# Cross-attention with scores in row tiles, the mask as a product, and norms applied on GpSimd

## What was changed

Four heads of every eight dimensions become one row tile of 32 partitions, and a score bank now holds one row tile of all four sequences. The mask is a bf16 product with a doubled identity that opens each bank. VectorE takes maxima from the bank and subtracts them; the scale moves into the exponent. Probabilities stay unnormalised: TensorE sums them over the keys against blocks of ones, ScalarE forms the inverse as exp(-ln(sum)), and VectorE multiplies the attended values by it. ScalarE writes two copies of the keys in place of eight and two of the values in place of four, and loads its function table once for exponent and logarithm. Copies of transposed x move from ScalarE to VectorE; from the third step on GpSimd applies the first norm, always the second, and adds the output bias to x beforehand. Mask loads are cut in three, and the second ranking of the logits comes one step later.

```diff
-                ge(pool, s.xn0, 2 * u - 2)
...
+            def apply0(u):
...
+                for i in range(2):
+                    pool.tensor_scalar(xn[:, par, i, :], X[:, 2 * u + i, :], mv[:, par, i, 0:1], rs[:, par, i:i + 1],
+                                       ALU.subtract, ALU.mult).then_inc(s.xn0_pool, 1)
...
+            for u in range(U):
+                if u + 3 < U:
+                    add_bias(u + 3)
+                rstd1(u)
+                apply1(u)
+                if u + 5 < U:
+                    rstd0(u + 5)
+                    apply0(u + 5)
...
+            def inverse_sums(u):
+                act.wait_ge(s.den_mm, u + 1)
+                act.activation(den[:, :], bank[3][:, 0:UT], ACT.Ln).then_inc(s.den_ln, 1)
+                act.wait_ge(s.den_ln, u + 1)
+                ge(act, s.at_done, u)
+                act.activation(inv[:, :], den[:, :], ACT.Exp, scale=-1.0).then_inc(s.den_inv, 1)
...
+            for step in range(U + 1):
+                now, before, later = step < U, 1 <= step, step + 1 < U
                 if before:
+                    probs_transposed(step - 1, 0)
...
+                if before:
+                    exps(step - 1, 2)
+                    probs_transposed(step - 1, 1)
+                    exps(step - 1, 3)
                     probs_transposed(step - 1, 2)
+                    probs_transposed(step - 1, 3)
                 if now:
+                    exps(step, 0)
                 if later:
+                    queries(step + 1, 1)
+                    queries(step + 1, 0)
                 if before:
+                    inverse_sums(step - 1)
...
+                if later:
+                    keys(step + 1, 0)
+                if now:
+                    exps(step, 1)
+                if later:
+                    keys(step + 1, 1)
+                    values(step + 1)
...
+            def scores(u):
...
+                pe.wait_ge(s.qk, QK * u + QK)
+                pe.wait_ge(s.v_copy, 2 * u + 2)
+                ge(pe, s.ssub, NG * u)
+                for r in (0, 2, 1, 3):
+                    h = slice(S * (r // 2), S * (r // 2) + S)
+                    pe.matmul(bank[4 + r][:, :].rearrange("p (b a k) -> p b a k", b=UB, a=2),
+                              twice[h, :, :].rearrange("p a q -> p (a q)"),
+                              maskb[h, UB * u:UB * u + UB, :].unsqueeze(2).to_broadcast([S, UB, 2, S]), start=True, stop=False)
+                for bi in range(UB):
+                    for r in range(NG):
+                        g = slice(32 * r, 32 * r + 32)
+                        mm = pe.matmul(bank[4 + r][:, P * bi:P * bi + P].rearrange("p (a k) -> p a k", a=2),
+                                       q2[g, u % 2, bi, :, :].rearrange("p a q -> p (a q)"),
+                                       k2[g, u % 2, :, S * bi:S * bi + S], start=False, stop=bi == UB - 1)
+                mm.then_inc(s.sc_mm, 1)
...
+            def sums(u):
+                pe.wait_ge(s.pt_copy, NG * u + NG)
+                for a2 in range(2):
+                    for r in range(NG):
+                        mm = pe.matmul(bank[3][32 * r:32 * r + 32, 0:UT].rearrange("p (b q) -> p b q", b=UB), ones32[:, a2, :],
+                                       pt[:, r, :, a2, :], start=a2 == 0, stop=a2 == 1)
+                mm.then_inc(s.den_mm, 1)
...
             for step in range(U + 3):
...
+                now, before, later = step < U, 1 <= step <= U, step + 1 < U
+                if 2 <= step < U + 2:
+                    project_out(step - 2)
+                if before:
+                    transpose_probs(step - 1, 1)
+                if 3 <= step:
+                    transpose_x2(step - 3)
+                if later:
+                    transpose_x(step + 1)
+                if now:
+                    scores(step)
...
+                if before:
+                    transpose_probs(step - 1, 2)
+                if 3 <= step:
+                    router(step - 3)
+                if before:
+                    transpose_probs(step - 1, 3)
+                if later:
+                    project(step + 1)
+                if before:
+                    sums(step - 1)
+                    attend(step - 1)
...
+                if now:
+                    transpose_probs(step, 0)
+                if later:
+                    values(step + 1)
...
+            def score_max(u, r):
+                dve.wait_ge(s.sc_mm, u + 1)
+                dve.tensor_reduce(smx[:, r, :], bank[4 + r][:, :].rearrange("p (i k) -> p i k", k=S), AX_X, ALU.max).then_inc(s.smax, 1)
...
+            def normalise(u):
+                dve.wait_ge(s.pv_mm, u + 1)
+                dve.wait_ge(s.den_inv, u + 1)
+                ge(dve, s.wo_mm, u - 1)
+                dve.tensor_tensor(aT[:, u % 2, :], bank[1][:, 0:UT], inv[:, :], ALU.mult).then_inc(s.at_done, 1)
...
             for step in range(U + 3):
-                now, late = step < U, 2 <= step < U + 2
+                now, before, after = step < U, 1 <= step <= U, 2 <= step < U + 2
+                if before:
+                    subtract_max(step - 1, 3)
+                if step + 3 < U:
+                    norm0(step + 3)
+                if after:
+                    residual(step - 2)
+                if step + 1 < U:
+                    x_transposed(step + 1)
+                if 3 <= step:
+                    x2_transposed(step - 3)
+                if after:
+                    norm1(step - 2)
                 if now:
                     score_max(step, 0)
...
+                if now:
+                    subtract_max(step, 0)
...
                 if now:
                     score_max(step, 1)
...
+                    score_max(step, 2)
+                    subtract_max(step, 1)
+                    score_max(step, 3)
+                if before:
+                    normalise(step - 1)
                 if now:
...
+                    subtract_max(step, 2)
...
-                if step == U + 1:
+                if step == U + 2:
+                    dve.wait_ge(s.lg_copy, U)
                     rank(slice(4, RANKED))
```

More of the change, by code:

```diff
@@ L279, in tokens, with masks @@
                 sp.dma_start(ctx_tok[:, 4 * q:4 * q + 4, :], cf[:, 4 * q:4 * q + 4, :]).then_inc(ctx_in[q], 16)
+            def masks(bs, sem):
+                for hh in range(2):
+                    sp.dma_start(mask_i[S * hh:S * hh + S, bs, :], b.mask[bs, :, :].rearrange("b q k -> q b k")).then_inc(sem, 16)
             tokens(0)
@@ L339, in rstd1, with apply1, mask_rest @@
                 pool.tensor_tensor(rs1[:, par, :], ve1[:, par, :], half_c[:, 0:2], ALU.pow).then_inc(s.rs1, 1)
[L341 to L351, removed]
+            def apply1(u):
+                par = u % 2
+                pool.wait_ge(s.rs1, u + 1)
+                for i in range(2):
+                    pool.tensor_scalar(b.x2n[:, 2 * u + i, 0:D], X[:, 2 * u + i, :], mv1[:, par, i, 0:1], rs1[:, par, i:i + 1],
+                                       ALU.subtract, ALU.mult).then_inc(s.xn1, 1)
+            def mask_rest(i):
+                pool.wait_ge(mask_rest_in[i], 32)
+                bs = slice(UB if i == 0 else NB // 2, NB // 2 if i == 0 else NB)
+                pool.tensor_scalar(maskb[:, bs, :], mask_i[:, bs, :], 0.0, UNSCORED, ALU.is_equal, ALU.mult).then_inc(s.maskb_rest, 1)
             rstd0(0)
+            one(pool.memset(v32[:, :, :, :, :], 0.0))
             rstd0(1)
-            rstd0(2)
+            one(pool.memset(ones32[:, :, :], 0.0))
+            for ah in range(2):
+                for a2 in range(2):
+                    at = 16 * ah + 8 * a2
+                    one(pool.memset(ones32[S * ah:S * ah + S, a2, at:at + DK], 1.0))
+            mask_rest(0)
+            rstd0(2)
+            apply0(2)
+            one(pool.memset(empty[:, :, :], 0.0))
+            one(pool.memset(empty[:, :, TO:TO + 1], NOWHERE))
+            add_bias(0)
+            mask_rest(1)
+            rstd0(3)
+            apply0(3)
+            add_bias(1)
             one = in_turn(pool, s.earlier)
@@ L359, in _, with tables @@
                                    pattern=[[1, E], [-1, E]], channel_multiplier=0))
[L360 to L371, removed]
+            rstd0(4)
+            apply0(4)
+            add_bias(2)
+            for u in range(U):
[6 more added lines that the diff above has]
+                    apply0(u + 5)
         @block.scalar
         def _(act):
+            def tables(which):
+                act.add_instruction(mybir.InstLoadActFuncSet(name=nc.get_next_instruction_name(), act_func_set_id=which))
+            tables(0)
             for i, w in enumerate((b.wq, b.wk, b.wv)):
                 act.dma_start(w_nat[:, i, :], w).then_inc(s.wqkv_in, 16)
[L379 to L382, removed]
             def ctx_transposed(q):
@@ L386, in ctx_transposed, with values @@
```

(224 more changed lines are left out.)

310 lines of the change are left out of this document (110 added, 200 removed).

## What the kernel has to compute

```python
q, k, v = heads(norm(x) @ Wq.T + bq), heads(ctx @ Wk.T + bk), heads(ctx @ Wv.T + bv)
scores = einsum('bhqd,bhkd->bhqk', q, k) / sqrt(8)
scores = where(mask[:, None] == 0, -1e9, scores)
attn = einsum('bhqk,bhkd->bhqd', softmax(scores, axis=-1), v)
x = x + tanh(g_xattn[0]) * (merge(attn) @ Wo.T + bo)
logits = norm(x) @ Wr      # top 2 of 8 experts follow, then block 1
```

## Where the time went without the edit

| what | us |
|---|---|
| time, median of 3 | 422.24 |
| profiled execution, its time / its span | 422.39 / 420.7 |
| VectorE, TensorE, ScalarE, GpSimd busy in the span | 296.5, 328.5, 209.8, 239.0 |
| VectorE reciprocals L690, 32 | 6.5 |
| VectorE first norm applied L649, 16 | 7.3 |
| VectorE residual L695 and L699, 8 each | 3.3 and 8.0 |
| ScalarE copies of keys L419, 64 | 32.5 |
| GpSimd subtractions L345 and products L350, 32 each | 33.4 and 34.3 |

### Profiler output for the unedited kernel

One profiled execution on the slowest core, in us unless ns is written; L12 is line 12 of the kernel. 1 busy time (PEld: TensorE's weight loads), 2 busy tenths in 40 slices (PEclk: granted clock), 3 DMA queues, 4 the chain that ended last, 5 costly groups with the idle time before them and its releaser, 6 DMA issues. The chain is left out here.

```text
span 420.7 us, 7909 instructions
## 1 busy us (share of the span) xinstructions
PE 328.5 (78%) x2543; PEld 231.2 (55%) x2543; DVE 296.5 (70%) x839; ACT 209.8 (50%) x548; POOL 239.0 (57%) x261
## 2 busy tenths in 40 slices
PE   4668897878675499900999999963459999999995
PEld 3345565546453366900999999953336635454443
DVE  3597999998887898350488656624954988776853
ACT  2679878786652064000555555633116728465342
POOL 5256787776582647773075667750698891333300
PEclk9989989998997599955899999995558999999998
DMA  9999800000000001113710001007000000000001
GB/s 162 275 338 241 131 3 1 2 2 2 1 2 2 0 25 48 51 51 106 174 42 27 30 31 38 27 17 199 1 0 2 2 1 0 2 2 26 26 1 52
DMA packets 38435, 22.51 MB, mean 54 GB/s; under 512 B 8770, under 2 KB 36074, under 8 KB 38394
## 3 DMA queue, kind: packets, MB, share of 16 engines
q1 hardware_dynamic: 35690, 17.57, 18.1%
q0 software_dynamic: 2272, 4.24, 3.1%
q10 hardware_dynamic: 432, 0.20, 0.2%
HBM read 14.12 MB, written 8.33 MB: 53 GB/s over the span
## 5 line engine op out<-in xcount | busy, mean ns | idle before, releaser
L915 ACT ACTIVATE hs<-bank,w_now 128x128 f32<-128x128 f32 x156 | 44.6, 369 | 66.1 <-PE bank L986 66.1
L893 POOL DMA_INDIRECT tokens_y<-xs,to_i x39 | 49.0, 1255 | 39.3 <-DVE xs L1164 24.6
L345 POOL TENSOR_TENSOR pr<-sc,smx 128x512 f32<-128x512 f32 x32 | 33.4, 1044 | 29.5 <-DVE smx L680 29.5
L548 PE MATMUL bank<-k,q 128*128 128x512 f32 x64 | 37.5, 672 | 11.4 <-ACT k L419 9.6
L986 PE MATMUL bank<-xsT,w_now 128*128 128x128 f32 x312 | 45.3, 290 | 0.9 <-DVE xsT L1158 0.7
L1651 PE MATMUL bank<-f_w1T,f_xs 128*64 128x512 f32 x192 | 44.7, 600 | 0.6 <-ACT f_xs L1433 0.3
L1153 DVE TENSOR_SCALAR w_now<-w_all 128x1156 f32 x39 | 30.1, 771 | 18.0 <-DVE xs L1164 17.0
L986 PEld LDWEIGHTS bank<-xsT,w_now 128*128 128x128 f32 x312 | 39.5, 198 | 4.6 <-DVE xsT L1158 3.1
L886 POOL DMA_INDIRECT slots_x<-x2n,slot_i x32 | 33.5, 1048 | 14.6 <-issue 9.4
L996 PE MATMUL bank<-w_now,hs 128*128 128x128 f32 x312 | 41.3, 275 | 0.3 <-ACT hs L915 0.3
L996 PEld LDWEIGHTS bank<-w_now,hs 128*128 128x128 f32 x312 | 38.1, 192 | 0.5 <-ACT hs L915 0.5
(11 more groups left out here) (274 smaller groups left out, 742.7 us busy)
## 6 DMA issues: line engine op xcount, KB each, us to landing
slots_x<-empty SPq DMA_DIRECT2D x3, 845.0 KB, 13.5
xs<-slots_x SPq DMA_DIRECT2D x3, 780.0 KB, 8.6
w_all<-in_L_ffn_Wfc SPq DMA_DIRECT2D x8, 256.0 KB, 6.0
w_all<-in_L_ffn_Wproj SPq DMA_DIRECT2D x8, 256.0 KB, 5.9
X<-in_x SPq DMA_DIRECT2D x4, 256.0 KB, 4.2
ctx_tok<-in_ctx SPq DMA_DIRECT2D x4, 256.0 KB, 4.6
mask_i<-in_mask_BxSxS_ik SPq DMA_DIRECT2D x2, 512.0 KB, 7.0
xT<-tokens_y SPq DMA_DIRECT2D x4, 256.0 KB, 4.6
```

The source lines that it names most:

```text
L345: pool.tensor_tensor(pr[:, u % 2, bi, :, :], sc[:, bi, :, :], smx[:, bi, :].unsqueeze(2).to_broadcast([P, NJ, S]), ALU.subtract).then_inc( ...
L548: pe.matmul(bank[4 + bi][:, :].rearrange("p (i k) -> p i k", k=S), q2[:, u % 2, bi, :], k8[:, u % 2, :, S * bi:S * bi + S], start=True, st ...
L893: pool.indirect_dma_start(b.tokens_y, bass.IndirectOffsetOnAxis(ap=to_i[:, j:j + 1], axis=0), xs[:, j, 0:D], None, bounds_check=2 * TOK - ...
L915: mm = act.activation(hs[:, j % 2, c, :], bank[2 + j % 2][:, P * c:P * c + P], ACT.Gelu_apprx_tanh, bias=w_now[:, j % 3, W_B + c:W_B + c + 1])
```

## Timing with the edit

Run time went down by 7.3%.

The changed kernel takes 392.72 us (median of 4 runs, 389.64 to 397.58) against 422.43 us. Without the longest, a run in the slower state, the median is 390.80 us, 31.6 us less than before, and the ratio is 0.9275, 95% interval 0.9195 to 0.9355.

A forecast was written before the change was run, and what follows sets the result against it. The prediction took VectorE to bound the attention loop, joined after the change by PE's score time in one chain. It summed 422.2 - 14 (loop) - 3 (start) + 4 (end) = 409 us, 8 times in 10 between 397 and 421.

The forecast's parts named there:

- VectorE is the bound of the loop before: Attention loop before: VectorE busy 9.76 of 10 us between 70 and 80 us, a step taking 13.0 us.
- The score time joins VectorE's chain, and that chain is the step: Attention loop: scores wait for all four banks' subtraction, one count releases all four maxima; chain gives 11.3 us a step.
- 9.3 us a step: Attention loop: VectorE's work left per step after its losses and about 1.2 us of gains; not expected as the step.
- A step of 11.3 us: Attention loop: bank passes, product, projection with transposes, and scores in a chain; 14 us saved in eight steps.
- The term for scores and mask, 3.4 us: Attention loop: scores taken at 3.4 us a step with weight loads in between, against 4.7 us before.
- a figure of 2.0 us for four tiles side by side with their mask: Attention loop: four row tiles at once make scores 1.2 us, plus a mask product of about 0.8 us.
- The product with the inverse: Attention loop, in the chain: VectorE's product behind logarithm and inverse, about 1.5 us with its wait.
- The projection and transposes ahead of the next scores: Attention loop, in the chain: output projection and transposes before the next step's scores, about 1 us.
- 3 us saved at the start: Start of the attention loop: a smaller first mask saves about 3 us.
- 4 us lost at the end: End of the attention loop: a later ranking and a longer single chain cost about 4 us.
- its two reasons: End of the attention loop: a ranking that waits for all logits, and the longer single chain; together about 4 us.
- The norm applies: Attention loop: VectorE loses two norm applies per step, 10.0 us in eight steps for the second.

## Review

### Why the prediction was wrong

**The main cause** of the 31.6 us is the attention loop, whose step fell from 13.39 to 8.64 us late in the loop. TensorE's own work in a step fell from 10.81 to 8.64 us, and the 2.58 us a step that it waited for ScalarE went to nothing. In the changed kernel TensorE's work sets the late steps. With 1.65 us of TensorE work added a step, by issuing the row tiles one row group after another, the step grew by 1.65 us; with 1.2 us of VectorE work added, by putting the norm applies back on VectorE, it grew by 0.1 us. VectorE stands close behind: with 2.7 us of key sums added to it the step grew by 0.9 to 1.2 us, and VectorE was full.

No one relief that was tried in the kernel before bears the gain. Leaving out VectorE's key sums alone gave 414.8 us; dropping reciprocals and GpSimd's products too, 413.1 us; six of the eight key copies too, 407.8 us; and cutting the score products to a quarter of their columns too, 402.2 us. The steps were 12.4, 12.4, 11.2 and 10.4 us. Within them TensorE waited 1.6, 1.6, 0.4 and 1.8 us; its work was 10.8 us in the first three and 8.5 us in the last. The shares hang on the order of the removals: the short scores cut 5.6 us as the last one and at most some 5 us alone, with 422.1 us, as VectorE was still busy 19.39 of 20 us.

The row tiles are the largest part of the change that a single undoing shows. With the same tiles issued one row group after another, the changed kernel took 408.6 us: 17.8 of the 31.6 us were gone. The scores of a late step took 2.82 instead of 1.17 us; in the first two steps they took 5.13 us each, and part of that was TensorE running slower there, as the unchanged mask products of the first step took 1.04 instead of 0.61 us.

**"VectorE is the bound of the loop before": VectorE was full, but it was not the only thing behind the 13.0 us a step.** It was busy 19.55 of 20 us between 60 and 80 us. With 2.7 us of sums a step left out it fell to 16.40 us, yet the step lost only 1.0 us: TensorE still waited 1.6 us a step, most of it for ScalarE.

**"The score time joins VectorE's chain, and that chain is the step": not borne out.** The swapped order, with 1.65 us more of step for 1.65 us more of scores, fits it, but TensorE was full there, 10.29 of 10.29 us, and would have given the same. What speaks against it is that VectorE had 1.2 us of idle time in a step of 8.64 us, that work added to VectorE in the middle of its maxima cost 0.1 us of a step, and that TensorE started the next mask 0.83 us after the last subtraction without having waited for it. The prediction counted TensorE's scores, projection and transposes, but not its whole work of a step, which is what the step came to. VectorE's work in turn, which the prediction put at 9.3 us a step, measured 7.42 us; its own terms give some 8 us.

**"A step of 11.3 us": wrong, and this is the step that failed.** It was a sum of four terms along that chain, 5.4 + 1.5 + 1.0 + 3.4 us. The eight bank passes took 8 x 0.68 = 5.4 us as said. The term for scores and mask, 3.4 us, measured 1.77 us, as mask and tiles took 0.61 and 1.17 us and overlap a little. The prediction had a figure of 2.0 us for four tiles side by side with their mask, of which no row gave the mask's 0.8 us, and raised it for weight loads; but the 32 weight loads, 0.98 us, ran inside the 1.17 us. The product with the inverse was put at 1.5 us with its wait; it and the logits added 0.6 us, since logarithm and inverse were done, at 70.21 us, before VectorE came to the product at 70.30 us. The projection and transposes ahead of the next scores, 1.0 us, measured 0.83 us. Of the 2.66 us of error 1.6 are the scores and 0.9 the product. The forecast of 409 us is within 1 us of what the tiles in turn measured, 408.6 us, but that is chance: mask and scores took 3.4 us there, the step 10.29 and not 11.3 us, and the slow first steps made up the rest.

The Trainium skill, "TensorE: Matmul & The Clock Gate", "Part 3: Packing small matmuls — row/col tiling", says that a weight load overlaps matmuls in flight only when its row group differs, and gives 3.07 times for four tiles of 512 columns. The traces agree with it as far as they go: 2.82 us with equal neighbours, 1.17 us with different ones, a factor of 2.4 at 128 columns. How much of that is the loads and how much the products side by side, they don't part.

**"3 us saved at the start": 1.4 us,** the first maxima moving from 19.2 to 17.8 us. TensorE's first transposes of x start at 8.79 us, after 2.33 us of waiting for the first norm apply, where they started at 7.13 us before; that apply had been held up beside a GpSimd fill (last section). Whether this is the missing 1.6 us wasn't tried. **"4 us lost at the end": 2.8 us,** from the last maxima to the first reduction of the stage behind; its two reasons weren't tried.

**The norm applies** were counted as VectorE's gain. Put back on VectorE in the changed kernel they cost 0.1 us of a late step and 395.7 us in all, 4.9 us more, though the runs of the two kernels overlap (393.7 and up against 394.6 and down); VectorE waited 5.2 us for GpSimd in the early steps. They took 0.34 and 0.40 us each there, where the second had taken 0.66 us in the kernel before, with GpSimd's heavier work beside it.

Open stays what divides the 10.4 us step of the stripped kernel before from 8.64 us. TensorE's work is nearly the same in both, 8.53 and 8.64 us; VectorE's is 9.90 against 7.42 us, and the stripped kernel's TensorE waits 1.8 us. So VectorE's load is the likely part, but the shorter residual, the applies and the order of the loop weren't tried alone.

### What to carry to other kernels

Where four engines pass a tile around and all are busy 74 to 98% of a step, removing work from the fullest one buys only the distance to the next wait. Cost the chain of a step, and beside it the whole work of each engine in a step: the step can't be shorter than the largest of these, which here was TensorE's 8.64 us, while the chain had given 11.3 us. For products with a contraction of 32, put tiles of different row groups next to each other in program order; the same instructions in the other order took 2.82 instead of 1.17 us.

### What the hardware showed that was not expected

Some of VectorE's instructions take longer while GpSimd runs. The maxima didn't: each took 686 to 689 ns in the kernel before, whatever GpSimd did. But the same apply of two tiles took 1.46 us beside GpSimd's products and 0.61 us in a late step without them:

```profile
79.96 1.46 DVE L669 TENSOR_SCALAR x2n<-X,mv,rs 128x128 f32<-128x128 f32 x2
...
80.30 1.04 POOL L350 TENSOR_TENSOR pr<-pr,rec 128x512 f32<-128x512 f32 x1
...
129.34 0.61 DVE L669 TENSOR_SCALAR x2n<-X,mv,rs 128x128 f32<-128x128 f32 x2
```

In the kernel before a product of two columns took 0.23 us; in the kernel after it takes 2.69 us, just as long as a GpSimd fill that starts with it:

```profile
5.99 0.23 DVE L721 TENSOR_SCALAR bias_q<-half,cols 128x2 f32<-128x2 f32 x1 [0.47 <-DMA cols<-in_L_xattn_bv]
...
5.91 2.69 DVE L771 TENSOR_SCALAR bias_q<-odd,cols 128x2 f32<-128x2 f32 x1 [0.56 <-DMA cols<-in_L_xattn_bv]
5.92 2.66 POOL L379 MEMSET v<- 128x3072 f32 x1
```

That looks like a wait, ended with the fill at 8.58 us, and not like a slower rate: the product ends at 8.60 us. The Trainium skill, "SBUF — State Buffer", "Who interferes with whom", says that VectorE's forms that use a second port share it with GpSimd as an exclusive lock, and the later one blocks. The trace agrees on the blocking, with 2.69 us for two columns; which of the two came later, their starts, 0.01 us apart, don't settle.
